# The softmax of a sliding-window attention reads its scores in PSUM, and look-ahead, buffers and batches change with it

## The chip, the cores and the metric

The kernel runs on one core of a Trainium2 chip. The metric is the device time in microseconds, as the median of several executions. The engines are PE (matrix multiply), DVE (vector), ACT (scalar), POOL (general) and SP, which only issues DMAs. PSUM is the memory that PE writes to: eight banks of 512 fp32 columns.

## The reference

Two decoder layers over x [2, 256, 256] (512 tokens of 256 features), six residual blocks, each followed by a layer norm: linear attention, cross attention to a memory, a sparse expert layer, then `L1_attn`, `L1_xattn` and an expert layer with 64 experts. The change lies in blocks four and five, which the kernel runs interleaved:

```python
# L1_attn: 32 heads of 8 features, windows of 128 tokens (T = 256, so two blocks per sequence)
scores = jnp.einsum('bhnrd,bhncd->bhnrc', qb, kw) * scale
valid = (dist >= 0) & (dist <= window) & (key_global >= 0)
scores = jnp.where(valid[None, None], scores, jnp.finfo(scores.dtype).min)
probs = jax.nn.softmax(scores, axis=-1)
out = jnp.einsum('bhnrc,bhncd->bhnrd', probs, vw)
# L1_xattn: 16 heads of 16 features, 1024 keys shared by both sequences
q = _fq_sym(q, axis=-1); k = _fq_sym(k, axis=-1); v = _fq_sym(v, axis=2)
attn = jax.nn.softmax(jnp.einsum('bhqd,bhkd->bhqk', q, k), axis=-1)
attn = _fq_unsigned(attn, axis=-1)              # rounded to 255 steps of the row's maximum
out = jnp.einsum('bhqk,bhkd->bhqd', attn, v)
```

## The kernel before

Each engine has one queue, written out by hand, and waits on semaphores. The 512 tokens are four tiles of 128 (i = 0 to 3). The function `mixed` of PE, DVE, ACT and POOL runs blocks four and five as one loop over a list `jobs`.

A **local job** ("L") is one item of `items1`: 1024 columns of scores for one token tile. In an even tile the window holds one block of keys, and the item is eight heads of 128 columns; there are 4 items per even tile. In an odd tile it holds two, and the item is four heads of 256 columns; there are 8 items per odd tile. That makes 24 local jobs, items 0 to 23. A **cross job** ("X") is one head of one token tile against all 1024 keys; there are 64, called units. The list begins with twelve L, goes on with the pattern L X L X X (six times, which uses up the other twelve L and 18 X: jobs 12 to 41), and ends with 46 X. Tile 2 has jobs 12, 14, 17 and 19, and tile 3 has 22, 24, 27, 29, 32, 34, 37 and 39.

Scores of job k go to `slot(k)`, two PSUM banks, and there are only two slots. In step k PE computes the scores of job k+3 (`scores`), then transposes the weights of job k (`turn`, fp32, through banks 4 and 5), then, for every second local item, multiplies by the values (`apply`), and, for every second unit of a batch, `apply_cross`, LAG = 4 steps late. DVE in step k takes the maxima of job k+2 (`largest`: `maxima` for L, `maximum` for X) and copies the transposed weights of job k out of PSUM (`evacuate`). ACT in step k computes the exponentials of job k (`weights` for L, `quantise` for X).

In `maxima`, one custom DVE instruction per head adds the mask `window` to the scores, writes the negated result to `p1` in SBUF and keeps its minimum; `weights` then works in place in `p1`, which has three buffers. So the slot is free as soon as DVE has read it: `slot_free` waits for `max1_ready`. A cross job is alike: `maximum` copies the scores to `sx` (three buffers), and POOL turns the maximum into a bias (L609) ahead of ACT.

The int16 weights of a unit, `px` (PX = 4 buffers), are transposed by the DMA engines (issued by SP, L421) into `pTx` (PT = 6 buffers), except for six units that PE transposes. `apply_cross` reads them in batches of BATCH = 2. Once per tile, a chain of small steps (`turn_wide`, `project`, the norm, `turn_x`, `queries`, `scale_queries`, `round_queries`, `stack_queries`) ends in SP's transpose of the queries (L416), which the tile's first cross job needs; it sits in SP's queue at the step `queries_at(i)`, and from tile 2 on it waits until all units of the tile two before have their scores.

Helpers: L854 is every dense product, L1041 the local scores, L1052 `turn`, L1071 `apply`, L1117 cross scores, L1144 `apply_cross`, L1510 the maxima of a local job, L1522 those of a cross job, L1539 `evacuate`, L781 and L792 the exponentials.

## Time and profile before

| | us |
|---|---|
| median of 3 runs | 465.35 |
| lowest and highest | 462.72, 467.98 |
| the profiled execution | 462.72 |
| its span in the profile | 461.0 |
| the loop of blocks four and five, first scores to last projection | 146.1 to about 357 |
| mean granted clock of PE | 0.906 of 2.4 GHz |

The profiled execution lies 1.7 us above its span, which is what stands around the program. Blocks one to three take the first 145 us and block six the last 100 us. The page's busy shares over the whole run are PE 80%, DVE 66%, ACT 46% and POOL 29%; they are means over stages with different limits.

### The profile page before, as it was taken

What the parts mean: (1) busy time and instruction counts of PE and PEld (TensorE: products, weight loads), DVE (VectorE), ACT (ScalarE), POOL (GpSimd) and SP (SyncE); (2) the same over time, 40 slices, a digit from 0 to 9 for tenths busy, and PEclk for the clock granted to TensorE, in tenths of its full rate; (3) what the DMA queues carried; (4) which work ended last, traced back from release to release, by engine and by line L of the source; (5) the groups of instructions that cost most, each with busy time, mean ns of one, the idle gap of its engine ahead of it and who ended that gap; (6) DMA issues with size and microseconds to landing.
All of it is one profiled execution on the core that took longest, in us unless ns stands there. A gap on an engine that the chain in (4) does not pass through costs nothing.

```text
span 461.0 us, 6823 instructions
## 1 busy us (share of the span) xinstructions
PE 368.5 (80%) x2257; PEld 229.6 (50%) x2275; DVE 303.3 (66%) x836; ACT 213.9 (46%) x537; POOL 134.9 (29%) x256
## 2 busy tenths in 40 slices
PE   5977886469978997687877576768887898999993
PEld 2535365324435575454555353435455544555662
DVE  4994388967834848868888758979993552222235
ACT  2664130172235943747676645588996311111100
POOL 6248746828743001401524002611120000000002
PEclk9988695969999559889998979999999899999997
DMA  8993100390000000212362367599999005012111
GB/s 247 313 363 51 1 2 1 95 454 1 0 0 2 1 1 1 47 24 48 68 115 48 68 93 137 111 173 153 170 169 250 29 1 146 26 47 67 47 46 46
DMA packets 84898, 42.20 MB, mean 92 GB/s; under 512 B 73536, under 2 KB 80640, under 8 KB 84416
## 3 DMA queue, kind: packets, MB, share of 16 engines
q1 hardware_dynamic: 82560, 41.71, 37.0%
q0 software_dynamic: 2304, 0.07, 1.4%
q8 instruction: 18, 0.29, 0.3%
q14 instruction: 16, 0.13, 0.1%
HBM read 21.58 MB, written 2.88 MB: 53 GB/s over the span
## 4 chain that ended last, share of the span: by engine, by line
PE 46%; DVE 24%; DMA 10%; issue 8%; POOL 6%; ACT 4%; SPq 1%; POOLq 0%; DVEq 0%; ACTq 0%
PE ps L854 25%; PE ps L1244 6%; PE ps L1041 5%; DVE area_b L1522 4%; PE ps L1052 4%; ACT area_b L792 3%; POOL deltas L525 2%; DVE area_a L1510 2%; DMA spent<-area_b 2%; PE ps L1071 2%; PE ps L1144 2%; DVE stats L1364 2%; DMA area_b<-area_b 2%; DMA area_b<-deltas 1%; DVE area_a L1357 1%
## 5 line engine op out<-in xcount | busy, mean ns | idle before, releaser
L792 ACT ACTIVATE area_b<-area_b,small 128x1024 int16<-128x1024 f32 x64 | 73.2, 1145 | 29.3 <-POOL small L609 22.5
L1522 DVE CUSTOM_DVE_ANT_0 area_b<-ps,zero,small 128x1024 f32<-128x1024 f32 x64 | 79.6, 1273 | 5.2 <-ACT area_b L792 3.9
L781 ACT ACTIVATE area_a<-area_a,small 128x256 f32<-128x256 f32 (+1 forms) x128 | 56.3, 441 | 24.2 <-DVE small L1510 24.1
L854 PE MATMUL ps<-xT_odd,early 128*128 128x512 f32 x128 | 58.3, 603 | 0.0
L1117 PE MATMUL ps<-area_b 128*128 128x512 bf16 x110 | 35.4, 393 | 22.2 <-DVE small L1522 14.5
L1646 DVE TENSOR_TENSOR area_b<-ps,area_b 128x512 f32<-128x512 f32 x16 | 11.1, 691 | 52.9 <-ACT area_b L829 52.9
L494 POOL TENSOR_SCALAR var_eps<-meanvar 128x1 f32<-128x1 f32 x24 | 6.7, 281 | 133.3 <-DVE meanvar L1365 133.1
L1510 DVE CUSTOM_DVE_ANT_0 area_a<-ps,window 128x256 f32<-128x256 f32 (+1 forms) x128 | 37.0, 350 | 9.4 <-PE ps L1041 9.4
L609 POOL TENSOR_SCALAR small<-small 128x1 f32<-128x1 f32 x64 | 12.4, 194 | 98.5 <-DVE small L1522 98.0
L1041 PE MATMUL ps<-area_a,w_keys 32*128 32x256 f32 (+1 forms) x160 | 32.3, 540 | 9.9 <-DVE small L1522 6.9
L854 PE MATMUL ps<-area_b,xT_even 128*128 128x512 f32 x64 | 31.4, 636 | 10.4 <-ACT area_b L742 10.4
L829 ACT ACTIVATE area_b<-ps 128x512 f32<-128x512 f32 x16 | 9.5, 596 | 64.4 <-PE ps L854 64.4
L854 PEld LDWEIGHTS ps<-xT_odd,early 128*128 128x128 f32 x128 | 24.6, 194 | 26.2 <-issue 25.8
L1052 PE MATMUL ps<-ident,area_a 128*128 128x128 f32 x192 | 32.9, 326 | 0.2 <-DVE spare L1539 0.2
L1052 PEld LDWEIGHTS ps<-ident,area_a 128*128 128x128 f32 x192 | 27.2, 168 | 11.3 <-issue 8.5
L1244 PE MATMUL ps<-area_a,area_b 128*128 128x256 f32 x128 | 29.8, 380 | 2.6 <-DVE area_b L1675 2.6
L1244 PEld LDWEIGHTS ps<-area_a,area_b 128*128 128x128 f32 x128 | 24.2, 190 | 11.3 <-issue 7.8
L525 POOL DMA_INDIRECT deltas<-entry_w,small x16 | 25.5, 1597 | 10.7 <-DMA deltas<-entry_w,small 3.9
L1539 DVE COPY spare<-ps 128x512 f32<-128x512 f32 x32 | 20.8, 680 | 10.9 <-PE ps L1052 10.7
L1041 PEld LDWEIGHTS ps<-area_a,w_keys 32*128 32x128 f32 x160 | 16.0, 224 | 19.5 <-DVE small L1522 9.4
L1117 PEld LDWEIGHTS ps<-area_b 128*128 128x128 bf16 x128 | 8.6, 98 | 33.7 <-DVE small L1522 23.6
L854 PEld LDWEIGHTS ps<-area_b,xT_even 128*128 128x128 f32 x64 | 12.3, 203 | 23.6 <-issue 23.6
(260 smaller groups left out, 694.0 us busy)
## 6 DMA issues: line engine op xcount, KB each, us to landing
early<-in_w_up_dram SPq DMA_DIRECT2D x1, 4096.0 KB, 16.0
area_b<-gates_out SPq DMA_DIRECT2D x16, 256.0 KB, 3.0
deltas<-area_b SPq DMA_DIRECT2D x1, 2112.0 KB, 17.7
area_b<-deltas SPq DMA_DIRECT2D x2, 1024.0 KB, 5.8
area_a<-in_w_down_dram SPq DMA_DIRECT2D x1, 2048.0 KB, 9.7
early<-in_ctxT_dram SPq DMA_DIRECT2D x1, 1024.0 KB, 12.6
early<-in_ctx_dram SPq DMA_DIRECT2D x1, 1024.0 KB, 14.1
early<-in_w_qkv_dram SPq DMA_DIRECT2D x2, 384.0 KB, 4.8
```

Of the source, the lines that this page charges most:

```text
L525: pool.indirect_dma_start(out=deltas, out_offset=bass.IndirectOffsetOnAxis(ap=place[:, j:j + 1], axis=0), in_=entry_w[:, j, :], in_offset= ...
L609: pool.tensor_scalar(nbx[:, u:u + 1], mxx[:, u:u + 1], -1.0, math.log(255.0), ALU.mult, ALU.add).then_inc(sem("biasx_ready"), 1)
L781: a = act.activation(own, own, ACT.Exp, bias=nmx1[:, n % 3, x:x + 1], scale=-1.0, accum_out=z1[:, i, h:h + 1])
L792: act.activation(px[:, u % PX, :], sx[:, u % 3, :], ACT.Exp, bias=nbx[:, u:u + 1], accum_out=zx[:, i, h:h + 1]).then_inc(sem("px_ready"), 1)
L854: mm = pe.matmul(dst, lhsT(c), rhs(c), start=start and c == 0, stop=stop and c == DC - 1, **kw)
L1041: mm = pe.matmul(dst, qT1[rows, c, i * P:(i + 1) * P], kT1[rows, c, heads, kt * P:(kt + 1) * P], start=True, stop=True)
L1052: mm = pe.transpose(bank(4 + x)[:, y * P:(y + 1) * P], p1[:, n % 3, (4 * x + y) * P:(4 * x + y + 1) * P], ident[:])
L1117: mm = pe.matmul(bank(2 * (k % 2) + half), qTx[:, i % 2, h, :], kTx[:, h // 2, half * 512:(half + 1) * 512], start=True, stop=True)
L1244: mm = pe.matmul(proj(i), hidden[:, g % 2, i * P:(i + 1) * P], w_down[:, g, :], start=g == 0 and i % 2 == 0, stop=g == NG - 1, skip_group_ ...
L1510: m = dve.tensor_tensor_reduce(p1[:, n % 3, own], slot(k)[:, own], window[:, nk - 1, 0:nk * P], -1.0, -LOWEST, ALU.add, ALU.min, nmx1[:, n ...
L1522: dve.tensor_tensor_reduce(sx[:, u % 3, :], slot(k), zero[:].broadcast_to([P, B * M]), qsc[:, i, h:h + 1], LOWEST, ALU.add, ALU.max, mxx[: ...
L1539: dve.tensor_copy(pT1[n % 3][:, 4 * x * P:4 * (x + 1) * P], bank(4 + x)).then_inc(sem("pT1_ready"), 1)
```

## The change

Seven edits. (1) `maxima` becomes one `tensor_reduce` over the 1024 columns of an item, straight from PSUM, which writes only the maxima. (2) The mask is put into PSUM by PE: `scores_local` first multiplies the identity by `window`, 512 bf16 columns into each of the two banks, and the scores accumulate on it. (3) `weights` reads the scores in the slot and writes `p1`, which has two buffers instead of three. (4) The slot of a local job is free only when ACT has read it: `slot_free` waits for `p1_ready`. (5) `lead(k)` issues scores three steps ahead only where the job two before is a cross job, and otherwise two. (6) `apply_cross` works on four units, with matmuls that alternate between two 32-column groups of PE, and PT goes from 6 to 8. (7) Two weight loads of block three get semaphores of their own.

```diff
-PT = 6
-BATCH = 2
+PT = 8
+BATCH = 4
...
-        p1 = carve("a", 18 * N, [3, 8 * P])
+        p1 = carve("a", 18 * N, [2, 8 * P])
...
-               for where, at in (("a", 0), ("a", N), ("b", 12 * N), ("b", 13 * N), ("spent", 0))]
+               for where, at in (("a", 0), ("a", N), ("a", 22 * N), ("a", 23 * N), ("b", 12 * N), ("b", 13 * N), ("spent", 0))]
...
+        def lead(k):
+
+            return 3 if k >= 3 and jobs[k - 2][0] == "X" else 2
...
-            load("w_router0", w_router0[:], t["w_router0"].rearrange(two, p=P), of="stage3")
-            load("w_ffn0", w_ffn0, t["w_ffn0"].rearrange(two, p=P), of="stage3")
+            load("w_router0", w_router0[:], t["w_router0"].rearrange(two, p=P))
+            load("w_ffn0", w_ffn0, t["w_ffn0"].rearrange(two, p=P))
...
-            def weights(n):
+            def weights(n, k):
...
+                act.wait_ge(sem("max1_ready"), n + 1)
+                if n >= 2:
+
+                    act.wait_ge(sem("pT1_ps"), 2 * (n - 1))
...
-                    if x % (len(heads) // 2) == 0:
-                        act.wait_ge(sem("max1_ready"), 2 * n + 1 + x // (len(heads) // 2))
-                    own = p1[:, n % 3, x * nk * P:(x + 1) * nk * P]
-                    a = act.activation(own, own, ACT.Exp, bias=nmx1[:, n % 3, x:x + 1], scale=-1.0, accum_out=z1[:, i, h:h + 1])
+                    a = act.activation(p1[:, n % 2, x * nk * P:(x + 1) * nk * P], slot(k)[:, x * nk * P:(x + 1) * nk * P],
+                                       ACT.Exp, bias=nmx1[:, n % 2, x:x + 1], accum_out=z1[:, i, h:h + 1])
...
                         if kind == "L":
-                            pe.wait_ge(sem("max1_ready"), 2 * (n + 1))
+                            pe.wait_ge(sem("p1_ready"), 2 * (n + 1))
...
+                    for x in range(2):
+                        pe.matmul(bank(2 * (k % 2) + x), ident_b[:], window[:, nk - 1, :], start=True, stop=False)
...
-                                           start=True, stop=True)
+                                           start=False, stop=b == nk - 1)
...
-                    c, pair = divmod(unit5(units[0])[1] // 2, P // PAIR)
-                    for u in units:
+                    for early_one, late_one in ((0, 2), (1, 3)):
                         for k in range(KT):
-                            mm = pe.matmul(bank(7)[pair * PAIR:(pair + 1) * PAIR, D + c * P:D + (c + 1) * P],
-                                           ivh[:, k * HX + unit5(u)[1], :], pTx[u % PT].bitcast(F16)[:, k * P:(k + 1) * P],
-                                           start=u == units[0] and k == 0, stop=u == units[-1] and k == KT - 1)
+                            for u in (units[early_one], units[late_one]):
+                                h = unit5(u)[1]
+                                c, pair = divmod(h // 2, P // PAIR)
+                                mm = pe.matmul(bank(7)[pair * PAIR:(pair + 1) * PAIR, D + c * P:D + (c + 1) * P], ivh[:, k * HX + h, :],
+                                               pTx[u % PT].bitcast(F16)[:, k * P:(k + 1) * P],
+                                               start=early_one == 0 and k == 0, stop=early_one == 1 and k == KT - 1)
...
-                for k in range(3):
-                    scores(k)
+                scores(0)
+                scores(1)
...
-                    if k + 3 < len(jobs):
-                        scores(k + 3)
+                    for ahead in (2, 3):
+                        if k + ahead < len(jobs) and lead(k + ahead) == ahead:
+                            scores(k + ahead)
...
-                    if n >= 3:
-
-                        dve.wait_ge(sem("pT1_ps"), 2 * (n - 2))
-                    for x in range(8 // nk):
-                        own = slice(x * nk * P, (x + 1) * nk * P)
-                        m = dve.tensor_tensor_reduce(p1[:, n % 3, own], slot(k)[:, own], window[:, nk - 1, 0:nk * P], -1.0, -LOWEST,
-                                                     ALU.add, ALU.min, nmx1[:, n % 3, x:x + 1])
-                        if x % (4 // nk) == 4 // nk - 1:
-                            m.then_inc(sem("max1_ready"), 1)
+                    if n >= 2:
+
+                        dve.wait_ge(sem("p1_ready"), 2 * (n - 1))
+                    dve.tensor_reduce(nmx1[:, n % 2, 0:8 // nk], slot(k).rearrange("p (h k) -> p h k", k=nk * P),
+                                      AX.X, ALU.max, negate=True).then_inc(sem("max1_ready"), 1)
```

How PE's queue stands at the opening of the loop, before (L1020 is the last work ahead of the loop, L1041 scores, L1052 `turn`, L1071 `apply`):

```order
48 L1020 MATMUL ps<-ident_b,area_a 128x128 x16
49 L1041 MATMUL ps<-area_a,w_keys 128x512 x8
50 L1052 MATMUL ps<-ident,area_a 128x128 x8
51 L1041 MATMUL ps<-area_a,w_keys 128x2x128 x4
52 L1052 MATMUL ps<-ident,area_a 128x128 x8
```

And after, where L1044 is the mask, L1050 the scores and L1061 `turn`:

```order
48 L1027 MATMUL ps<-ident_b,area_a 128x128 x16
49 L1044 MATMUL ps<-window,ident_b 128x512 x2
50 L1050 MATMUL ps<-area_a,w_keys 128x512 x2
51 L1044 MATMUL ps<-window,ident_b 128x512 x2
52 L1050 MATMUL ps<-area_a,w_keys 128x512 x2
53 L1044 MATMUL ps<-window,ident_b 128x512 x2
54 L1050 MATMUL ps<-area_a,w_keys 128x512 x2
55 L1061 MATMUL ps<-ident,area_a 128x128 x8
56 L1044 MATMUL ps<-window,ident_b 128x512 x2
57 L1050 MATMUL ps<-area_a,w_keys 128x512 x2
```

Before, the scores of four jobs stand ahead of the first `turn`; now three do, each behind its mask.

PE's queue in the mixed part, around jobs 29 to 32, before (L1117 cross scores, L854 a dense product, L1144 `apply_cross`):

```order
159 L1041 MATMUL ps<-area_a,w_keys 128x2x128 x4
160 L1117 MATMUL ps<-area_b 128x512 x2
161 L854 MATMUL ps<-wqx,spare 128x256 x2
162 L1052 MATMUL ps<-ident,area_a 128x128 x8
163 L1117 MATMUL ps<-area_b 128x512 x2
164 L1041 MATMUL ps<-area_a,w_keys 128x2x128 x4
165 L1052 MATMUL ps<-ident,area_a 128x128 x8
166 L1144 MATMUL ps<-area_a,area_b 32x128 x16
```

The same place after (L1126 cross scores, L860 the dense product; `apply_cross` follows as 32 matmuls at L1155 whose `pTx` alternates):

```order
178 L1044 MATMUL ps<-window,ident_b 128x512 x2
179 L1050 MATMUL ps<-area_a,w_keys 128x2x128 x4
180 L1126 MATMUL ps<-area_b 128x512 x2
181 L860 MATMUL ps<-wqx,spare 128x256 x2
182 L1061 MATMUL ps<-ident,area_a 128x128 x8
183 L1126 MATMUL ps<-area_b 128x512 x2
184 L1044 MATMUL ps<-window,ident_b 128x512 x2
185 L1050 MATMUL ps<-area_a,w_keys 128x2x128 x4
186 L1061 MATMUL ps<-ident,area_a 128x128 x8
187 L1155 MATMUL ps<-area_b 32x128
188 L1155 MATMUL ps<-spent,area_b 32x128
```

Where a local job stands two before, its scores now stand in the step of that local job's own `turn`, with the next cross job's scores beside them.

DVE's queue for two local jobs with a cross job between them, after (L1520 is the new reduction, L1547 `evacuate`, L1530 a cross job's maxima):

```order
324 L1520 TENSOR_REDUCE small<-ps 128x4
325 L1530 ISA area_b,small<-ps,zero,small 128x1024
326 L1530 ISA small 128x1
327 L1520 TENSOR_REDUCE small<-ps 128x4
328 L1547 COPY w_qkv1<-ps 128x512 x2
```

Each L1520 stands where four pairs of L1510 rows stood (eight in even tiles); the order of the rest on DVE is unchanged.

## Rows read from the trace of the kernel before

**Rows 1.** Windows: us, busy (x) of PE, PEld, DVE, ACT, POOL; PEclk, DMA share, GB/s.
```profile
146.00:200.00 54.00, 43.94 (x329) 29.80 (x334) 38.48 (x182) 32.16 (x145) 7.03 (x13) 0.72 0.06 11
200.00:276.00 76.00, 56.32 (x551) 38.85 (x550) 60.56 (x195) 47.87 (x149) 17.52 (x44) 0.91 0.39 71
276.00:353.00 77.00, 58.01 (x583) 35.90 (x590) 66.01 (x124) 63.10 (x107) 20.01 (x69) 1.00 0.85 155
```

**Rows 2.** Groups by form, 200 to 276 us: xcount, busy, mean ns, idle before.
```profile
L1522 DVE CUSTOM_DVE_ANT_0 area_b<-ps,zero,small 128x1024 f32<-128x1024 f32 x18 | 22.7, 1276 | 0.7 <-PE ps L1117 0.7
...
L781 ACT ACTIVATE area_a<-area_a,small 128x256 f32<-128x256 f32 x32 | 15.8, 496 | 8.7 <-DVE small L1510 8.6
...
L1510 DVE CUSTOM_DVE_ANT_0 area_a<-ps,window 128x256 f32<-128x256 f32 x32 | 11.6, 417 | 8.0 <-PE ps L1041 8.0
...
L1539 DVE COPY spare<-ps 128x512 f32<-128x512 f32 x16 | 10.2, 677 | 1.8 <-PE ps L1052 1.8
...
L781 ACT ACTIVATE area_a<-area_a,small 128x128 f32<-128x128 f32 x24 | 9.3, 388 | 2.6 <-DVE small L1510 2.6
...
L1510 DVE CUSTOM_DVE_ANT_0 area_a<-ps,window 128x128 f32<-128x128 f32 x24 | 5.2, 283 | 0.0
```

**Rows 3.** Timeline, the loop's opening.
```profile
146.13 1.14 PE L1041 MATMUL ps<-area_a,w_keys 32*128 32x512 f32 x8 [0.28 <-DVE area_a L1498]
147.29 0.29 DVE L1510 CUSTOM_DVE_ANT_0 area_a<-ps,window 128x128 f32<-128x128 f32 x1 [1.42 <-PE ps L1041]
...
149.12 3.77 PE L1041 MATMUL ps<-area_a,w_keys 32*128 32x512 f32 x8 [1.86 <-DVE small L1510]
```

**Rows 4.** Chain that ended last, 144 to 202 us: start, us, what.
```profile
152.89 1.90 PE ps L1052 x8
154.79 2.01 PE ps L1041 x8
...
162.60 1.87 PE ps L1071 x32
...
176.23 0.34 DVE area_a L1510
...
181.00 1.02 PE ps L1052 x8
182.02 1.01 PE ps L1071 x32
...
192.05 4.34 DMA area_b<-xT_even
...
200.65 1.06 PE ps L1041 x4
```

**Rows 5.** Groups by form, whole run: rows near the changed operations.
```profile
L1650 DVE TENSOR_REDUCE area_b<-area_b 128x64 f32<-128x384 f32 x4 | 3.2, 812 | 0.1
...
L800 ACT ACTIVATE spare<-ps 128x256 f32<-128x256 f32 x4 | 1.5, 383 | 11.9 <-PE ps L1102 11.9
```

**Rows 6.** Timeline, 224 us: a pair of 512-column bf16 matmuls.
```profile
224.88 0.60 PE L1117 MATMUL ps<-area_b 128*128 128x512 bf16 x2
```

**Rows 7.** Windows with a lowered clock (columns as in Rows 1).
```profile
149.00:172.00 23.00, 22.88 (x112) 14.96 (x112) 16.30 (x87) 17.69 (x86) 0.40 (x1) 0.50 0.00 1
...
247.00:252.00 5.00, 5.00 (x54) 3.46 (x54) 3.62 (x13) 3.80 (x11) 2.70 (x7) 0.66 0.29 57
```

**Rows 8.** Timeline: the DMA queue and PE at 262 us, ACT's last local exponential.
```profile
262.12 1.71 SPq L421 DMA_TRANSPOSE pTx_last<-area_b  x1
...
265.90 1.01 PE L1144 MATMUL ps<-spent,area_b 128*32 128x128 f16 x8 [4.20 <-DMA pTx_last<-area_b]
...
272.13 0.49 ACT L781 ACTIVATE area_a<-area_a,small 128x256 f32<-128x256 f32 x1
```

**Rows 9.** Timeline of SP's queue near the end, and PE's last cross pieces.
```profile
331.04 2.67 SPq L421 DMA_TRANSPOSE area_a<-area_b  x2
...
352.42 1.78 PE ps L1144 x32
```

More of the change, by code:

```diff
@@ L213, in build @@
         wide_z = carve("spare", 5 * N + DC * P, [2, D])
-        nmx1, z1, rz1 = tiny([3, 2 * HU]), tiny([TT, H1]), tiny([TT, H1])
+        nmx1, z1, rz1 = tiny([2, 2 * HU]), tiny([TT, H1]), tiny([TT, H1])
         vTx = carve("a", 13 * N, [DC, B * M])
@@ L759, in mixed @@
                         if kind == "L":
-                            weights(n)
+                            weights(n, k)
                         else:
@@ L972, in stage3 @@
             def stage3():
-                pe.wait_ge(sem("in_stage3"), 2 * 16)
+                pe.wait_ge(sem("in_w_router0"), 16)
+                pe.wait_ge(sem("in_w_ffn0"), 16)
                 pe.wait_ge(sem("nb2_ready"), TT)
@@ L1051, in turn @@
                         for y in range(4):
-                            mm = pe.transpose(bank(4 + x)[:, y * P:(y + 1) * P], p1[:, n % 3, (4 * x + y) * P:(4 * x + y + 1) * P], ident[:])
+                            mm = pe.transpose(bank(4 + x)[:, y * P:(y + 1) * P], p1[:, n % 2, (4 * x + y) * P:(4 * x + y + 1) * P], ident[:])
                         mm.then_inc(sem("pT1_ps"), 1)
```

## The prediction

> **What bounds the kernel now.** I read the windows by stage first, since only blocks four and five change. The loop has three parts [rows 1]: twelve local jobs (146 to 200 us), the mixed jobs 12 to 41 (200 to 276), and cross jobs alone (276 to 353). In the first part PE is busy 43.9 of 54 us at a mean clock of 0.72, and the chain of work shows why it is the bound: from 152.9 to 172 us it is PE alone, at half clock, `turn` 1.90, scores 2.01, `apply` 1.87 [rows 4, 7]. Later the same pieces take 1.02, 1.06 and 1.01 us [rows 4]. The part ends with the transposed queries of tile 0: their DMA starts at 192.05 and takes 4.34 us [rows 4], and PE waits for it. In the mixed part DVE is busy 60.6 of 76 us, PE 56.3 and ACT 47.9 [rows 1]: no engine is full, they hand work to each other. In the last part all three work, PE at full clock 58.0 of 77 us, DVE 66.0, ACT 63.1, and the DMA engines are busy 0.85 of the time [rows 1].
>
> **DVE's maxima.** A local item costs DVE now four times 0.34 us in an odd tile (the spacing in the chain, [rows 4]), 1.4 us, and in an even tile about 1.7 us (the eight of item 0 run from 147.29 until PE is released at 149.12, [rows 3]). The new reduction over 1024 PSUM columns is not in the trace. The nearest row by size and source is the cross maximum, also 1024 fp32 columns from PSUM: 22.7 us for 18, 1.26 each, less where they overlap [rows 2]. The dearer bound is the strided reduction of block six, 812 ns for 384 elements [rows 5], which makes 2.17 us for 1024. The new one reads contiguously, so I take 1.25. It saves 0.15 us in each of 16 odd items and 0.45 in each of 8 even ones, 6 us of DVE in all. None of it helps where PE or ACT is awaited.
>
> **PE's mask.** Two bf16 matmuls of 512 columns each per item. A pair of the same shape shows 0.60 us with its tail [rows 6], of which the stream is held for about 0.22 each, 0.44 a pair; at half clock twice that, 0.88. The bounds are 0.44 and 0.60 a pair: 24 items are 10.6 to 14.4 us of PE at full clock.
>
> **ACT.** The exponentials take 496 ns for 256 columns and 388 for 128, one behind the other [rows 2], 2.0 us an odd item and 3.1 an even one. From PSUM, the copy of 256 columns by ACT takes 383 ns [rows 5]: at most 0.11 less each, at least nothing. Over the 64 exponentials of the mixed part's twelve items that is 0 to 7 us; I take 2, since the exponential's accumulator is read behind it as before. The Trainium skill, VectorE: DVE Perf Modes, section on the TRN2 errata, gives ScalarE a fixed 172 cycles from PSUM and 224 from SBUF at 1.2 GHz; by that an estimate is 43 ns each, 2.8 us in place of my 2, and the forecast would be 0.8 us lower. The copy's row has that direction, and more of it.
>
> **PE's cross pieces.** A unit is eight fp16 matmuls, now one after the other: the last four units, 32 matmuls, take 1.78 us [rows 9]. `apply`, which alternates over four 32-column groups, does 16 fp32 products, shown as 32 records, in 1.01 us, while four fp32 transposes over the full width, shown as 8 records, take 1.02 [rows 4]. So groups run side by side, and a batch of four units should take PE between 0.9 us (two at a time) and 1.8 (none). I take 1.0: 13 us less of PE over 64 units. Little of it lies on the path: in the last part SP starts two transposes in 2.67 us [rows 9], so 1.3 us per unit, and PE needs less than that already (58.0 us for 46 units and the rest, [rows 1]). What is left is the tail: those last 1.78 us become 1.0. With a little in the stalls before it I count **-1**. PT = 8 frees buffers no later than now; nothing. The two semaphores of edit 7: nothing, the loads land long before.
>
> **The wait that is added.** This is the core. A slot of a local job is now held through ACT's work, and behind PE's wait for it stand `turn`, `apply` and the next cross job's scores, so DVE has nothing to read.
>
> First part. Scores of job 2 wait now for the maxima of job 0, until 149.12 [rows 3]. After: mask and scores of job 0 until about 147.7, reduction to 149.0, eight exponentials to 152.2, so job 2 starts 3.1 us later. Then PE is the bound as before, with 0.88 us more per job: `turn` 1.9, scores 2.9, and 1.9 of `apply` every second step. If the clock returns at 173 as now, PE has by then done the scores of job 5 and the `turn` of job 3, where before it had scores of job 7, `turn` 4 and `apply` 1. On at full clock (mask and scores 1.5, `turn` 1.04, `apply` 1.0, the norm's chain as now) step 7 issues the queries of tile 0 about 4.0 us later, and their transpose lands at 200.4. The wait of 5 us that PE spent before is then spent on masks and on `turn` and `apply` of step 10. The scores of job 14 start at about 202.5 instead of 200.65 [rows 4]. So this part costs little, some 2 us, because the stall absorbs it.
>
> Mixed part. One cycle of five jobs, L5 X6 L7 X8 X9, from the end of the exponentials of L5, full clock: mask and scores of L7 to 1.8; reduction to 3.1; exponentials to 5.1; only then scores of X9 to 5.7 and its maximum to 7.0. Meanwhile PE does mask and scores of L10 and `turn` of L7 until 8.3, and `evacuate` follows to 9.1; the reduction of L10 ends at 10.4 and its exponentials at **12.4**. In even tiles each exponential step is 1.1 longer, so up to 14.6. The same sum for now gives 9.5 us: DVE never waits for ACT there. But 76 us for six cycles are 12.7 each [rows 1], so 3.2 us a cycle are other things: cross pieces of 1.78 per four units on PE, half clock, DVE's steps of the norm, and stalls such as the 4.20 us at 265.90 where PE waits for a transpose issued at 262.12 [rows 8]. In the new cycle DVE and PE have idle time in which most of these fit.
>
> The sum from 202.5: 14.6 + 13.5 + 3 x 12.4 + 5.1 (the last half cycle, to the exponentials of job 39) = 70.4; less 2 for ACT; plus 4 for DVE's other work (60.6 less 22.7, 11.6 and 5.2, and less 16 for the 25 copies, sixteen of which are 10.2 [rows 1, 2], is 5, and POOL's answers), of 0 to 8 on the path; plus 2 for the DMA stall of 6 us, of which 4 lie beside the chain. That is 74.4, so 276.9. Now the last local exponential ends at 272.6 [rows 8]. The difference is +4.3 with mask pairs at 0.44; at 0.55 and with the half clock that the trace shows in this part [rows 7], six to ten masks more dearly, it is **+6**.
>
> **The sum.** 462.7 (profiled) + 6 - 1 = 467.7. The profiled execution is the lowest of three, 2.6 below the median, so the forecast beside the median is 465.35 + 5 = **470.3 us**.
>
> **Rivals.**
> First, the clock returns early: **465**, chance 0.25. The half-clock stretch from 149 to 172 us has no bf16 matmul in it (only fp32 scores, transposes and one `apply`), and lasted 23 us. The shorter one around 248 us had cross scores and cross pieces, in bf16 and fp16, before it rose [rows 7]. The masks put bf16 work into every step. If PE is at full clock from about 158, step 7 comes at 181.5 and the queries land at 194; the mixed part then starts at 197 and ends at 272: +0 to -1. Against: the opening wait grows to 4 us, and no row shows what alone makes the clock rise. The Trainium skill, TensorE: Matmul & The Clock Gate, section on the HAM clock gate, says that the default is the throttled clock and that activity releases it; the stretch to 172 us, busy 22.9 of 23 us at 0.50 [rows 7], fits that poorly.
> Second, relief wins: **459**, chance 0.12. If ACT is always ahead because the cross jobs between give it time, the slot's wait costs nothing, and the mixed part loses 3 us of DVE, 4 of cross pieces on PE against 5 of masks, and the last part 4 where PE is awaited; 465.35 - 6. For it: DVE is the busiest engine in both parts [rows 1]. Against: in my cycle ACT's result is awaited twice in each.
> Third, the chain is longer: **478**, chance 0.18. The rest of 3.2 us a cycle does not fit beside the chain (four us more), and the DMA stall comes on top (four), or the reduction costs 2.17, 0.9 more at three places a cycle. It decides from about 13.8 us a cycle on.
> My forecast has 0.45.
>
> **Range and chances.** A change of 1% is about what a measurement of this kernel tells from none. Faster than 460.7: the second rival and a bit of the first, 0.15. Within 1%: most of the first and the lower half of the forecast's own spread (466 to 475), 0.38. Slower than 470.0: the rest, 0.47. The range is 460 to 478: it leaves out the faster half of the second rival and the slower half of the third.
>
> **What the new profile should show.** The reduction at about 1.25 us. A wait of PE's mask matmul (its first) for ACT's exponentials as the largest in 200 to 276 us, where L1041 waited for DVE. The opening wait at 148 us about 4 us long. DVE's busy time in the mixed part down to about 57 and its share lower. Cross pieces of 1.0 us per four units, with no gain in the last part, still 1.3 to 1.7 us per unit. The clock between 150 and 173 us: 0.50 if the forecast holds, higher if the first rival does. I am wrong if PE's wait for ACT is small, or if the last part turns out to hang on PE.

## The result, and the profile after

The changed kernel took **481.14 us** (median of 4 runs, 479.13 to 483.24) beside 465.9 us for the kernel before on the same chip: ratio 1.0334, 95% interval 1.026 to 1.0409. It is slower by 3.3%, where the forecast was 470.3 us in a range of 460 to 478. Here and below the medians are of all executions, while a ratio leaves out slow ones, over 1.5% above the fastest of the same kernel, so it can differ from the quotient of the medians. The profiled executions are 479.2 and 461.0 us long, so 18.2 us are to be found; that is 3 us more than the medians differ by, since the profiled execution of the kernel before was its fastest. The first view is the windows by stage, of the changed kernel. Its columns: window, its length, busy time (instructions) of PE, weight loads, DVE, ACT and POOL, TensorE's granted clock, DMA share, GB/s. The stages are the local jobs alone, the mixed part (its last local exponential ends at 289.95 us), the cross jobs alone, and block six.

```profile
146.00:200.00 54.00, 45.31 (x375) 28.06 (x379) 34.31 (x53) 30.17 (x145) 7.04 (x13) 0.87 0.06 11
200.00:290.00 90.00, 67.78 (x532) 42.48 (x539) 55.83 (x90) 44.70 (x146) 17.14 (x42) 0.77 0.36 59
290.00:373.00 83.00, 54.13 (x589) 29.53 (x600) 68.12 (x128) 64.82 (x109) 20.43 (x71) 0.92 0.84 146
373.00:479.20 106.20, 93.33 (x344) 55.54 (x344) 37.76 (x84) 15.64 (x27) 4.22 (x10) 0.97 0.20 61
```

Beside [rows 1]: the first stage still ends near 200 us; the mixed part lasts until 290 us instead of 272.6 [rows 8], +17.3 us; from there to the end it is 189.3 us after and 188.4 before. So in this comparison nearly all of the 18.2 us arise while local and cross jobs are mixed, at a clock of 0.77 where it was 0.91. Next the groups of 200 to 290 us (busy us, mean ns of one, then the idle time before them and who ended it). They answer to [rows 2].

```profile
L1530 DVE CUSTOM_DVE_ANT_0 area_b<-ps,zero,small 128x1024 f32<-128x1024 f32 x17 | 21.6, 1278 | 4.1 <-PE ps L1126 4.1
...
L786 ACT ACTIVATE area_a<-ps,small 128x256 f32<-128x256 f32 x32 | 14.7, 472 | 21.9 <-DVE small L1520 21.9
...
L1126 PE MATMUL ps<-area_b 128*128 128x512 bf16 x30 | 11.7, 462 | 9.7 <-ACT area_a L786 5.8 <-DMA area_b<-xT_even 2.9 <-DVE small L1530 0.6
...
L1520 DVE TENSOR_REDUCE small<-ps 128x4 f32<-128x1024 f32 x8 | 9.7, 1213 | 14.7 <-PE ps L1050 14.7
...
L1044 PE MATMUL ps<-window,ident_b 128*128 128x512 bf16 x18 | 6.9, 449 | 7.2 <-ACT area_a L786 4.5 <-DVE small L1530 2.3 <-issue 0.3
```

DVE's reduction costs 1.21 us, the exponential from PSUM 472 ns beside 496. No engine is busier than 67.8 of 90 us. The idle time forms a ring, a chain of waits that closes on itself: ACT waits for the reduction (21.9 us here, and 5.2 more in even tiles), the reduction for PE's scores (14.7), PE for ACT (5.8 + 4.5).

The ring in its bare form stands in the chain of work of the changed kernel at 265.85 us (start, duration, what). This is one local job, and the one two places behind it:

```profile
264.56 1.22 DVE small L1520
265.81 0.04 ACT area_a L786
265.85 0.33 issue
266.18 1.57 ACT area_a L786 x7
267.75 0.05 issue
267.80 0.60 PE ps L1044 x2
268.40 1.09 PE ps L1050 x8
269.51 1.23 DVE small L1520
270.81 0.33 issue
```

Exponentials 1.94, mask 0.60, scores 1.09, reduction 1.23, with gaps: 4.96 us from exponential to exponential. In the kernel before the same distance was 3.3 to 4.2 us. But the bare ring comes once in five jobs, so it can't be the whole of 17 us. One place where more arises is in PE's timeline from 232.55 us on (start, duration, operation, idle time before it):

```profile
232.55 0.44 PE L1098 MATMUL ps<-ident,spare 128*128 128x128 f32 x2 [0.35 <-POOL spare L565]
234.40 0.38 PE L1044 MATMUL ps<-window,ident_b 128*128 128x512 bf16 x1 [1.41 <-ACT area_a L786]
234.71 1.96 PE L1050 MATMUL ps<-area_a,w_keys 32*128 32x256 f32 x8
236.60 1.03 PE L1126 MATMUL ps<-area_b 128*128 128x512 bf16 x2
237.43 1.91 PE L1061 MATMUL ps<-ident,area_a 128*128 128x128 f32 x8
239.27 1.89 PE L1155 MATMUL ps<-area_a,area_b 128*32 128x128 f16 x32
241.09 1.41 PE L860 MATMUL ps<-wo,spare 128*128 128x256 f32 x4
```

First 1.41 us of waiting for ACT, in which `turn`, cross pieces and `project` stand behind the waiting mask; then all of these in one go at half clock (scores 1.96 instead of 1.13 us, `turn` 1.91 instead of 1.04). `project`, which tile 1's norm needs, ends at 242.5. The next local reduction starts at 247.37.

The opening, again the chain of the changed kernel. It answers to [rows 3, 4]:

```profile
148.44 1.24 DVE small L1520
...
149.70 2.91 ACT area_a L786 x16
...
152.66 0.79 PE ps L1044 x2
153.45 2.00 PE ps L1050 x4
155.46 1.90 PE ps L1061 x8
...
162.11 0.85 PE ps L1044 x2
162.97 1.19 PE ps L1050 x8
164.15 1.03 PE ps L1061 x8
...
193.52 6.09 DMA area_b<-xT_even
```

Job 2 starts 3.5 us later than before (152.66 against 149.12), and the clock is back at 163 us instead of 172.

A second wait is new there, and the forecast has no term for it. With two buffers of `p1` instead of three, the exponentials of an item wait until `turn` has read the item two before. This is the opening's entry for it in the changed kernel's waits, 146 to 206 us (total us, times, longest):

```profile
ACT area_a L786 <- PE ps L1061: 8.5, 4, 3.4
```

The kernel before has no such wait there, nor has e5 below, which keeps three buffers.

### The profile page after: what moved, and what is told of

Read it like the earlier page. It is cut to its first block, busy times and chain, and to the rows that moved or that the text cites. A ratio compares the mean times of both kernels' runs of the same rounds, so it can differ in the third digit from the quotient of the medians.

```text
span 479.2 us, 6706 instructions
## 1 busy us (share of the span) xinstructions
PE 375.5 (78%) x2300; PEld 223.8 (47%) x2323; DVE 295.9 (62%) x604; ACT 210.6 (44%) x537; POOL 134.9 (28%) x256
## 4 chain that ended last, share of the span: by engine, by line
PE 48%; DVE 16%; DMA 12%; ACT 8%; issue 7%; POOL 6%; SPq 1%; POOLq 0%; DVEq 0%; ACTq 0%
PE ps L860 25%; PE ps L1256 6%; PE ps L1050 5%; DMA area_a<-area_b 4%; PE ps L1061 4%; ACT area_a L786 3%; ACT area_b L798 3%; POOL deltas L529 2%; DVE small L1520 2%; DMA area_b<-in_idx_row_dram 2%; PE ps L1044 2%; PE ps L1126 2%; PE ps L1155 2%; DVE area_b L1530 1%; DMA area_b<-deltas 1%
## 5 line engine op out<-in xcount | busy, mean ns | idle before, releaser
L1530 DVE CUSTOM_DVE_ANT_0 area_b<-ps,zero,small 128x1024 f32<-128x1024 f32 x64 | 79.9, 1273 | 11.3 <-PE ps L1126 6.1
L786 ACT ACTIVATE area_a<-ps,small 128x256 f32<-128x256 f32 (+1 forms) x128 | 52.0, 429 | 46.4 <-DVE small L1520 37.9
L1126 PE MATMUL ps<-area_b 128*128 128x512 bf16 x114 | 39.0, 423 | 28.5 <-DVE small L1530 18.9
L860 PE MATMUL ps<-xT_odd,early 128*128 128x512 f32 x128 | 57.3, 594 | 0.0
L1520 DVE TENSOR_REDUCE small<-ps 128x4 f32<-128x1024 f32 (+1 forms) x24 | 29.2, 1217 | 33.7 <-PE ps L1050 33.7
L613 POOL TENSOR_SCALAR small<-small 128x1 f32<-128x1 f32 x64 | 12.4, 194 | 110.6 <-DVE small L1530 110.1
L860 PE MATMUL ps<-area_b,xT_even 128*128 128x512 f32 x64 | 31.5, 638 | 10.3 <-ACT area_b L746 10.3
L860 PEld LDWEIGHTS ps<-xT_odd,early 128*128 128x128 f32 x128 | 24.1, 190 | 25.7 <-issue 25.2
L1050 PE MATMUL ps<-area_a,w_keys 32*128 32x256 f32 (+1 forms) x160 | 33.9, 540 | 0.0
L1061 PE MATMUL ps<-ident,area_a 128*128 128x128 f32 x192 | 32.9, 327 | 0.0
L1061 PEld LDWEIGHTS ps<-ident,area_a 128*128 128x128 f32 x192 | 27.8, 170 | 10.8 <-issue 6.9
L1126 PEld LDWEIGHTS ps<-area_b 128*128 128x128 bf16 x128 | 8.7, 101 | 48.2 <-DVE small L1530 31.5
L786 ACT ACTIVATION_READ_ACCUMULATOR area_a<-ps,small 128x1 f32 x128 | 27.3, 213 | 0.0
L1547 DVE COPY spare<-ps 128x512 f32<-128x512 f32 x32 | 20.9, 679 | 6.0 <-PE ps L1061 5.6
L860 PEld LDWEIGHTS ps<-area_b,xT_even 128*128 128x128 f32 x64 | 12.4, 204 | 23.5 <-issue 23.5
```

The costliest lines, as they stand in the source:

```text
L613: pool.tensor_scalar(nbx[:, u:u + 1], mxx[:, u:u + 1], -1.0, math.log(255.0), ALU.mult, ALU.add).then_inc(sem("biasx_ready"), 1)
L786: a = act.activation(p1[:, n % 2, x * nk * P:(x + 1) * nk * P], slot(k)[:, x * nk * P:(x + 1) * nk * P], ACT.Exp, bias=nmx1[:, n % 2, x:x ...
L860: mm = pe.matmul(dst, lhsT(c), rhs(c), start=start and c == 0, stop=stop and c == DC - 1, **kw)
L1050: mm = pe.matmul(dst, qT1[rows, c, i * P:(i + 1) * P], kT1[rows, c, heads, kt * P:(kt + 1) * P], start=False, stop=b == nk - 1)
L1061: mm = pe.transpose(bank(4 + x)[:, y * P:(y + 1) * P], p1[:, n % 2, (4 * x + y) * P:(4 * x + y + 1) * P], ident[:])
L1126: mm = pe.matmul(bank(2 * (k % 2) + half), qTx[:, i % 2, h, :], kTx[:, h // 2, half * 512:(half + 1) * 512], start=True, stop=True)
```

## The experiments

Each kernel was compared with the kernel before on its own chip; the ratios come with 95% intervals. The last columns are read from one profile each: when the exponentials of job 14 start (the second local job of the mixed part, the one whose scores the forecast begins its sum with), when those of job 39 start (the last local job), and the time between. In e4, e11 and e13 the window is added nowhere. In the diffs, `...` marks lines left out.

| kernel | ratio | 95% | job 14 | job 39 | between |
|---|---|---|---|---|---|
| before | 1 | | 204.8 | 270.6 | 65.8 |
| changed | 1.0334 | 1.026 to 1.041 | 205.7 | 288.0 | 82.3 |
| e12 changed, again | | | 204.7 | 283.2 | 78.5 |
| e2 look-ahead alone | 0.988 | 0.982 to 0.994 | 198.5 | 268.3 | 69.8 |
| e16 the same, again | 0.9882 | 0.980 to 0.997 | 200.3 | 269.9 | 69.6 |
| e1 + slot held | 0.9943 | 0.990 to 0.999 | 198.4 | 269.1 | 70.8 |
| e9 look-ahead + mask, not held | 0.9916 | 0.988 to 0.995 | 196.0 | 270.7 | 74.8 |
| e5 look-ahead + held + mask | 1.0175 | 1.011 to 1.024 | 203.2 | 280.1 | 76.9 |
| e3 mask alone | 1.0113 | 1.002 to 1.021 | 200.2 | 273.7 | 73.5 |
| e6 changed, old cross pieces | 1.0226 | 1.016 to 1.029 | 204.7 | 284.0 | 79.2 |
| e4 changed, no mask | 1.0037 | 0.999 to 1.009 | 197.4 | 271.4 | 74.0 |
| e13 mask's matmuls in `turn` | 1.0153 | 1.007 to 1.024 | 198.4 | 276.2 | 77.8 |
| e14 half of the mask earlier | 1.016 | 1.007 to 1.025 | 205.0 | 281.1 | 76.1 |
| e15 mask twice | 1.0481 | 1.039 to 1.057 | 210.3 | 296.7 | 86.4 |
| e11 mask's matmuls ahead of the slot's wait | 1.0354 | 1.024 to 1.047 | 219.8 | 291.7 | 72.0 |
| e10 changed + six matmuls there | 1.0718 | 1.062 to 1.082 | 225.9 | 305.4 | 79.6 |
| e7 cross pieces alone | 0.9974 | 0.994 to 1.001 | 204.8 | 271.6 | 66.9 |
| e8 look-ahead + cross pieces | 0.9906 | 0.985 to 0.996 | 199.1 | 269.9 | 70.7 |

Two kernels were profiled twice. Their second profiles differ by up to 1.8 us at job 14 (e2 and e16) and by 3.8 us between the jobs (changed and e12), so smaller differences in these columns prove nothing by themselves.

**Which edit.** Four kernels: the wait held, the look-ahead, the mask, and the changed kernel without it.

e1, look-ahead and held slot on the kernel before:

```diff
+        def lead(k):
+
+            return 3 if k >= 3 and jobs[k - 2][0] == "X" else 2
...
-                            pe.wait_ge(sem("max1_ready"), 2 * (n + 1))
+                            pe.wait_ge(sem("p1_ready"), 2 * (n + 1))
...
+                    for ahead in (2, 3):
+                        if k + ahead < len(jobs) and lead(k + ahead) == ahead:
+                            scores(k + ahead)
```

> The kernel before, with two things alone: scores of a local job are given out two jobs ahead instead of three (three only behind a cross job), and a local job's slot comes free when ACT's exponentials are done instead of when DVE's maxima are. DVE's pieces, the exponentials on SBUF and the serial cross pieces stay. Theory H (the held slot puts exponentials, next scores, maxima and next exponentials in a row, and that is the loss): the row here is longer than in the changed kernel, since DVE's maxima in it cost 1.4 to 1.7 us instead of 1.22, so 480 to 492 us. Theory M (the mask matmuls on PE are the loss, at half clock 0.85 us each pair): no change, 463 to 469. Theory A (the look-ahead alone): the same as the run with the look-ahead alone.

Measured 465.16 beside 468.4 us (0.9943). My first theory, H, that the held slot is the loss, falls: beside e2 it costs about 0.6%, with intervals that overlap, and with the look-ahead the kernel is slightly faster than before.

e2, the look-ahead of that diff without the wait:

> The kernel before, with the look-ahead of the changed one alone (two jobs ahead, three behind a cross job); the slot comes free with DVE's maxima as before. Theory H: a slot is free as early as before and the scores stand one job later in PE's queue, so little happens, 464 to 470 us. Theory A: most of the 15 us come from here, 475 to 482. Theory M: no change.

Measured 463.72 beside 468.4 us: 0.988. The look-ahead of two is a gain, 1.2%, which none of my theories had.

e3, the mask alone:

```diff
+                    for x in range(2):
+                        pe.matmul(bank(2 * (k % 2) + x), ident_b[:], window[:, nk - 1, :], start=True, stop=False)
...
-                                           start=True, stop=True)
+                                           start=False, stop=b == nk - 1)
```

> The kernel before, with the two mask matmuls of 512 columns ahead of each local job's scores alone. DVE still adds the window, so the mask is added twice. 24 pairs at 0.43 us (full clock) to 0.85 (half): at most 10 to 20 us of PE time if all of it stood on the path. Theory M: 472 to 482 us. Theory H: PE's time lies beside DVE's in the opening and partly on the path in the mixed part, 465 to 470. Theory T (PE's idle time lets the clock fall, and that makes its pieces longer): more PE work ahead of the scores holds the clock up, 462 to 467.

Measured 472.51 beside 468.4 us: 1.0113.

e4, those lines taken back out of the changed kernel:

> The changed kernel without its mask matmuls: the window is not added anywhere, so this leaves a part of the computation out. Theory M: all of the loss goes, 464 to 468 us. Theory H: the row of exponentials, scores, maxima loses 0.43 to 0.6 us of its 5 to 6 us a local job, eleven jobs in the mixed part and twelve ahead of it, 474 to 478. Theory T: PE has less to do, the clock falls further, 478 to 484.

Measured 470.83 beside 468.4 us: 1.0037. By these ratios the mask is 3.0% of the changed kernel, 14 us, nearly as theory M said; on the kernel before it is 1.1%. So neither theory alone is right. The 3.0% is an upper value: in e12 below the changed kernel came out nearer to the kernel before.

**Mask and held slot together.** e5 is e1 and the mask's lines:

```diff
+                            pe.wait_ge(sem("p1_ready"), 2 * (n + 1))
...
+                    for x in range(2):
+                        pe.matmul(bank(2 * (k % 2) + x), ident_b[:], window[:, nk - 1, :], start=True, stop=False)
```

> The kernel before with look-ahead of two, the slot held until ACT's exponentials are done, and the mask matmuls (the window is added twice, by PE and by DVE). Known now: held slot and look-ahead together 465.2 against 468.4 for the kernel before in the same call, mask matmuls alone 472.5. Theory S (the mask stands in the row exponentials, mask, scores, maxima only where the slot is held, so the two edits are dear together): 465 + 10 to 12 = 475 to 478 us. Theory M (each mask pair costs PE its own time, whatever holds the slot): 465 + 4 to 5 = 469 to 470.

Measured 477.13 beside 469.12 us: 1.0175, within theory S's 475 to 478 us.

e9 is the same with the slot given back by DVE, as before:

```diff
-                            pe.wait_ge(sem("p1_ready"), 2 * (n + 1))
+                            pe.wait_ge(sem("max1_ready"), 2 * (n + 1))
```

> The kernel before with look-ahead of two and the mask matmuls, the slot given back by DVE's maxima as before (the window is added twice). With the look-ahead alone the ratio to the kernel before was 0.988; with the slot held through ACT as well, the mask cost 0.023 of it (0.9943 to 1.0175). Theory S (the mask is dear because the held slot puts it in the row with ACT's exponentials): here it costs half of that or less, ratio 0.996 to 1.002. Theory M (its price does not depend on the slot but on PE's queue): 0.988 + 0.023 = 1.008 to 1.015.

Measured 465.44 beside 469.97 us: 0.9916. With e1 and e2 this makes a square. Slot given back early: 0.988 without mask, 0.9916 with it. Slot held: 0.9943 without, 1.0175 with it. The mask costs 0.4% in the one row and 2.3% in the other; the held slot 0.6% without mask and 2.6% with it. The small ones (0.4, 0.6) lie within their intervals, the large ones don't. So the two edits are dear together, which is what theory S forecast, though e9 lies below its range of 0.996 to 1.002.

Where they are dear is another matter, and the table shows it. Up to job 14 the mask takes 2.5 us off with the slot given back early (198.5 to 196.0) and adds 4.8 with it held (198.4 to 203.2). From job 14 to job 39 it adds 5.0 and 6.1, which are the same within 3.8. So the extra price of the pair shows in the opening, where local jobs follow each other, and is not shown in the mixed part. In the opening two things differ. The exponentials of item 5 start at 165.8 us in e2 and 163.8 in e9, at 167.2 in e1 and 169.2 in e5; in this stretch the granted clock differs too, as the windows of e9 and then e5 show:

```profile
149.00:162.00 13.00, 11.19 (x88) 5.84 (x90) 12.78 (x80) 12.50 (x65) 0.00 (x0) 1.00 0.00 1
```

```profile
149.00:162.00 13.00, 10.34 (x33) 4.70 (x32) 9.18 (x67) 9.78 (x50) 0.00 (x0) 0.68 0.00 1
```

From there to item 12 it takes 26.1 us in e2 and 25.9 in e9, 24.6 in e1 and 27.7 in e5: the mask costs nothing outside the ring and 3 us in it. So of some 7 us, 3 to 4 arise where the ring is the only difference seen, and 4 where the clock may have its part; no run separates these.

The chain of e1 shows the ring without the mask:

```profile
236.44 0.72 ACT area_a L785 x3
237.34 1.18 ACT area_a L785 x5
238.57 1.16 PE ps L1045 x8
239.79 0.30 issue
240.18 0.34 DVE area_a L1515
```

and its next exponentials start at 240.56, 4.1 us after the first. ACT can start there on the first half of a job's maxima; in the changed kernel it waits for the whole reduction.

**Place or PE's time.** Three kernels put the mask's matmuls elsewhere, all (e11, e13) or half of them (e14); two add more, outside the ring (e10) or in it (e15). e11, at the head of the step, ahead of PE's wait for the slot:

```diff
-                        pe.matmul(bank(2 * (k % 2) + x), ident_b[:], window[:, nk - 1, :], start=True, stop=False)
...
+                    if k < len(jobs) and jobs[k][0] == "L":
+                        if jobs[k][1]:
+                            pe.wait_ge(sem("pT1_ready"), 2 * jobs[k][1])
+                        for _ in range(2):
+                            pe.matmul(bank(4), ident_b[:], window[:, 0, :], start=True, stop=True)
```

> The changed kernel with each local job's two mask matmuls moved: the same two matmuls of 512 columns, but to a bank that holds nothing and at the head of the step, ahead of PE's wait for the slot, so that they run beside ACT's exponentials (the window is added nowhere: that part of the computation is left out). The changed kernel without any mask matmuls gave a ratio of 1.0037. Theory S (what costs is the mask's place between the slot's release and the scores): 1.002 to 1.010. Theory M (PE's time as such): 1.022 to 1.035, as the changed kernel.

Measured 487.73 beside 469.97 us: 1.0354. That is theory M's number, but the run doesn't decide: the move brought a wait of its own, for DVE's copy of the previous local item (`evacuate`), and most of the loss lies up to job 14, 14 us later than in the changed kernel, while from job 14 to job 39 it took 72.0 us. These waits of PE stand in its profile for 200 to 270 us (total us, times, longest):

```profile
PE ps L1197 <- DVE spare L1550: 3.7, 3, 1.5
...
PEld ps L1197 <- DVE w_qkv L1550: 3.1, 2, 1.9
```

e10 has the changed kernel's mask and six such matmuls:

```diff
+                        for _ in range(6):
+                            pe.matmul(bank(4), ident_b[:], window[:, 0, :], start=True, stop=True)
```

> The changed kernel with six more bf16 matmuls of 512 columns (to a bank that holds nothing then) at the head of each local step, ahead of PE's wait for the slot: about 1.3 us of PE at full clock, 2.6 at half, where PE idles anyway. Theory T (PE's idle time lets the granted clock fall to half, and that makes masks, scores and the pieces of the norm twice as long): the clock of 200 to 290 us rises from 0.77 to above 0.9 and the time falls, 470 to 477. If the clock is no cause, the filling stands ahead of the turn and the scores and the time rises, 483 to 495.

Measured 503.82 beside 469.97 us: 1.0718, above both of its ranges. The window of 200 to 290 us of e10:

```profile
200.00:290.00 90.00, 74.75 (x632) 43.17 (x644) 56.23 (x91) 45.60 (x162) 21.41 (x49) 0.96 0.29 45
```

The clock rose from 0.77 to 0.96, and the time to 21 us above the changed kernel's in the same comparison (482.85, e12). All of that lies ahead of job 14 (225.9 instead of 204.7), where e11's extra wait stands too. From job 14 to job 39 it took 79.6 us, as the changed kernel did (82.3 and 78.5). So here a higher clock didn't pay for its filling; what the clock costs by itself isn't settled.

e12 is the changed kernel again, without an edit:

> The changed kernel once more, beside the other three on their chip, and with a second profile. Ratio 1.026 to 1.041 as measured. Its profile shows how much the stages of one kernel vary: if the opening part and the mixed part are where they were within 2 us, differences between kernels of more than that can be read from single profiles.

Measured 482.85 us beside 469.97, a quotient of 1.027; it gave no interval. Its executions took 475.08, 482.43, 483.27 and 483.86 us. So the changed kernel can run in 475 us, and its 1.0334 may be some tenths of a per cent too high, and with it every difference that is taken to it here: by 1.027 the mask in e4 is 2.4%, 11 us.

e13, the matmuls in `turn`, behind waits that are there anyway:

```diff
+                        for _ in range(2 * (1 - x)):
+                            pe.matmul(bank(4), ident_b[:], window[:, 0, :], start=True, stop=True)
                         for y in range(4):
```

> The changed kernel with the two mask matmuls of 512 columns moved to the head of turn, behind waits that turn has anyway and behind the next scores in PE's queue, into the bank that turn fills next (the window is added nowhere: that part is left out). PE does as much as in the changed kernel, but not between the slot's release and the scores. The changed kernel without any mask: ratio 1.0037. Theory S (the place in the row is what costs): 1.005 to 1.015. Theory M (PE's time as such): 1.023 to 1.035, as the changed kernel.

Measured 477.43 beside 469.31 us: 1.0153, the upper end of theory S's range. Against the changed kernel 1.8% come back by moving the matmuls (1.2% against e12's quotient), and 1.2% against e4 remain; the second figure lies within the intervals. Job 14 comes 7.3 us sooner than in the changed kernel, so the place counts in the opening; between job 14 and job 39 (77.8 us) no gain is shown. Nor is the new place free of waits: ACT waits for `turn`, where they now stand.

e14, half of the mask earlier:

```diff
-                    slot_free(k)
...
+                        if k >= 2 and jobs[k - 2][0] == "L":
+                            pe.wait_ge(sem("p1_ready"), 2 * jobs[k - 2][1] + x + 1)
+                        elif x == 0:
+                            slot_free(k)
```

> The changed kernel with the whole computation, where the mask matmul of a slot's first bank waits only for the first half of ACT's exponentials (that bank is then read), and only the second bank's mask and the scores wait for both halves. Half of the mask, 0.22 us at full clock and 0.43 at half, leaves the row. Theory S: with 24 jobs 5 to 8 us less than the changed kernel, ratio 1.015 to 1.022. Theory M: PE's time is unchanged, 1.026 to 1.035.

Measured 477.0 beside 469.31 us: 1.016, against 1.0334 for the changed kernel. Same work on every engine, and where the job two before is a local one, one of the two masks runs beside ACT's second half: 1.7% back. The intervals all but touch (1.0247 and 1.026), and against e12's quotient it is 1.1%, so its size is rough. The direction is theory S's, but its place isn't: job 14 comes only 0.7 us sooner, though the opening has most of these pairs. The support is weak.

e15, the mask twice:

```diff
-                    for x in range(2):
+                    for y, x in enumerate((0, 1, 0, 1)):
...
+                        pe.matmul(bank(2 * (k % 2) + x), ident_b[:], window[:, nk - 1, :], start=True, stop=y < 2)
```

> The changed kernel with each mask pair written twice, both times between the slot's release and the scores (the result is the same). Theory S: once more what the first pair cost, 10 to 14 us, ratio 1.055 to 1.065. If the first pair only filled a gap up to a point and the row decides from there, the second costs 24 pairs in full, 0.43 to 0.85 us each, 10 to 20 us: the same range. Below 1.045 both theories are wrong.

Measured 492.99 beside 469.31 us: 1.0481, 1.5% above the changed kernel, 7 us. That misses my 1.055 to 1.065: a second pair costs about half of the first, though the intervals overlap. Its clock in 200 to 290 us was 0.88 instead of 0.77, which repays a part; that this is the reason was not tested.

**The cross pieces.** e6 takes them out of the changed kernel, e7 puts them alone into the kernel before, e8 joins them to the look-ahead:

```diff
-                    for u in units:
+                    for early_one, late_one in ((0, 2), (1, 3)):
                         for k in range(KT):
+                            for u in (units[early_one], units[late_one]):
```

> The changed kernel with the cross pieces as before: batches of two units, one unit after the other, six buffers. If the side by side pieces and the batch of four are worth what the prediction gave them (1 us): 481 to 483. Theory B (a batch of four collects its units later, so that its work comes in one lump of 1.07 to 1.9 us in front of a local job's scores): 476 to 480, below the changed kernel.

> The kernel before with the change of the cross pieces alone (batches of four, two groups side by side, eight buffers; the two further buffers lie in the idle odd half of xT instead of in the freed score buffer). Worth what the prediction gave: 1 us less than before, 464 to 467 beside 465 to 468. Theory B (the lump of four delays local scores): 468 to 472. The pieces save 13 us of PE in all, so if PE decided the mixed part it would be 458 to 462.

> The kernel before with the look-ahead of two jobs (three behind a cross job) and the cross pieces of the changed kernel; slot, maxima, mask and exponentials as before. The look-ahead alone gave 463.7 against 468.4. If the gains add: 459 to 463 where the cross pieces are worth 1 to 4 us. Theory B: 465 to 468.

Measured 480.22 beside 469.12 us (1.0226); 468.53 beside 469.12 (0.9974, 0.994 to 1.001); 465.25 beside 469.12 (0.9906, 0.985 to 0.996, where the look-ahead alone gave 0.988). On the kernel before the edit is worth at most 0.6%. In the changed one it may even cost something, but 1.0226 and 1.0334 are of different comparisons and their intervals touch. Why the shorter pieces bring nothing shows in the windows of 290 to 370 us, first that of the kernel before, then that of e7:

```profile
290.00:370.00 80.00, 62.24 (x549) 38.60 (x555) 62.13 (x128) 59.70 (x103) 17.23 (x60) 0.98 0.79 152
```

```profile
290.00:370.00 80.00, 57.00 (x571) 30.95 (x571) 61.50 (x126) 61.07 (x104) 18.28 (x62) 0.90 0.78 152
```

PE lost 5 us of busy time, and the stage's length is set by others.

**The version that beats both.** e16 is e2 once more:

> The kernel before with the look-ahead of two jobs (three behind a cross job) alone, a second time, as the version to keep. Ratio 0.988 with 0.9824 to 0.9936 before; with a second kernel containing it 0.9906, and with masks 0.9916. If the gain is real: 0.984 to 0.993 again.

Measured 464.77 beside 469.31 us: 0.9882 (0.980 to 0.997). The kernel before with `lead` alone is the fastest of all, by 1.2% in two comparisons; e8 and e9 lie within its interval.

## Why the prediction was wrong, step by step

- **DVE's maxima at 1.25 us**: right, 1.21. **ACT from PSUM**: the 32 exponentials of 256 columns are 24 ns shorter each, 0.8 us in all (the prediction's second estimate had 43 ns); with the even tiles' some 1 us, not 2. No gain in time is shown from both together: from e5 (1.0175) to e6 (1.0226), which adds them and the two buffers of `p1`, the time rises by 0.5%, though the intervals overlap. A likely reason is that one reduction hands over whole what eight or four small ones handed over by halves; no run tests it alone, and the two buffers, behind which ACT waits 8.5 us in the opening, are a rival that no run removes.
- **PE's mask, 0.44 to 0.60 us a pair**: the piece was right at full clock (0.60 at 267.80, 0.85 at half clock), its place was not weighed enough. I put 0.44 to 0.55 into the ring and nothing on what stands behind it. It costs 11 to 14 us in the changed kernel, 0.46 to 0.58 for each of 24 pairs. A pair took PE 0.60 us at full clock and 0.79 to 1.06 at the lower one, so most of it wasn't hidden.
- **Cross pieces at 1.0 us per batch of four**: right. The tail is in the chain of the changed kernel at 372.98; at half clock it was 1.89:

```profile
282.33 1.89 PE ps L1155 x32
...
372.98 1.08 PE ps L1155 x32
```

- **First part**: job 2 +3.5 us (forecast +3.1), the queries' transposes landed at 199.6 (200.4), and job 14's exponentials began 0.9 us later (some 2). The size was right partly by luck: the forecast kept the clock low until 173 us, and it was back at 163, nearly as the first rival had it, whose 465 us didn't follow; what the clock gave back, other terms took, among them ACT's wait for `turn`. e1 and e2 show what was hidden: without the mask this part ends 6 us sooner than before, which the look-ahead of two brings and the mask with the held slot takes away (e5: 203.2).
- **Mixed part, the step that failed**: "In the new cycle DVE and PE have idle time in which most of these fit." (These are the 3.2 us a cycle, from 76 us for six cycles; from job 14 to job 39, five cycles, the kernel before took 65.8 us, 13.2 each, so they were 3.7.) The bare cycles were right: items 13 to 15 of the even tile took 14.7 us (14.6 forecast), the bare odd cycle from 265.81 to 278.0 took 12.2 (12.4). The two odd cycles with a tile's norm and queries took 16.4 and 17.2 us (232.18, 248.6, 265.81) where 12.4 and some of 3.2 had been allowed. In e1, with the slot held but no mask, three odd cycles took 36.1 us (34.7 in the kernel before): there the side work does fit. With the mask too (e5) they took 38.8, with all edits but the mask (e4) 39.5, and with all 45.8, or 41.5 in e12. So what the step had wrong is that masks and the rest of the edits leave room beside the chain. At 232.55 us the profile shows how: side work stands in PE's queue behind the waiting mask and then runs in front of the next scores, at half clock. How much of the 45.8 comes that way, by the mask or by the other edits, isn't separated. In numbers: last local exponential at 289.95 instead of my 272.6 + 6.
- **Third rival**: its condition came true (three odd cycles in 45.8 us, 15.3 each, where it decided from 13.8), its price of 478 was 3 us short. It had 0.18. By e12's profile, 13.8 each, it stands on the line.
- **A term that was missing**: the look-ahead by itself. I priced it only as part of the wait. It gives 1.2%, all of it up to job 14 (6.3 us sooner; between job 14 and job 39 the time rises from 65.8 to 69.8), so the other edits cost some 4.5% together, not 3.3.
- **Last part**: no gain, as said. PE's wait for ACT did become its largest in the mixed part, 5.8 + 4.5 us, as forecast.

What stays open: how much of the 1.6% between e5 and the changed kernel (1.0% by e12) is the whole-slot handover, the two buffers of `p1`, the clock (0.89 and 0.77 in 200 to 290 us) or the cross batches; and how much of the dear pair in the opening is the ring and how much the clock. They can't be separated within the intervals.

## What to carry to other kernels

When a buffer is held longer, list what stands between its release and the next release: an instruction added inside that ring can be paid for the most part, while outside it can cost a fraction (here 2.3% against 0.4%). Two edits that are each nearly free (held slot 0.6%, mask 0.4%) can be dear together, so price the pair. And one large operation in place of many small saves busy time but gives up the handover by halves; ask who was starting on the first half (here the saving brought no time, and the reason was not tested). Last, read a difference stage by stage before naming its place: the dear pair showed in the opening, not where the kernel as a whole had lost most.

## What the runs showed of the hardware

The busier of two stretches can have the lower granted clock. In 149 to 162 us the kernel before had PE busy 12.88 of 13 us at 0.50, the level of 1.2 GHz; e3, which differs by the bf16 mask matmuls alone, shows full clock (2.4 GHz) there with PE less busy. The window of the kernel before, then of e3:

```profile
149.00:162.00 13.00, 12.88 (x47) 7.88 (x48) 10.81 (x67) 13.00 (x68) 0.00 (x0) 0.50 0.00 1
```

```profile
149.00:162.00 13.00, 11.97 (x96) 6.00 (x92) 12.91 (x79) 12.91 (x67) 0.00 (x0) 1.00 0.00 1
```

e2 and e9, which differ in the same way, had 0.54 (PE busy 11.75 us) and 1.00 (11.19). In both pairs the kernel with the mask reached job 14 sooner, by 4.6 and 2.5 us, so with the slot given back early the mask repaid a part of its price in the opening, likely by the clock. With the slot held the clock came back less (0.50 in e1, 0.68 in e5), and job 14 came 4.8 us later. The reverse in e7: cross pieces in half the time, PE busy 57.0 instead of 62.2 us, and the clock 0.90 instead of 0.98 in the same stretch.
